# A two-layer conditioned transformer on one core: first modulation rows by a matmul, an early TensorE warm-up, and the attention's h transposed by a DMA

**Profile.** One profiled execution on the slowest core, in us unless ns is written; L12 is line 12 of the kernel. 1 busy time (PEld: TensorE's weight loads), 2 busy tenths in 40 slices (PEclk: granted clock), 3 DMA queues, 4 the chain that ended last, 5 costly groups with the idle time before them and its releaser, 6 DMA issues.

```text
span 327.3 us, 9139 instructions
## 1 busy us (share of the span) xinstructions
PE 290.7 (89%) x3728; PEld 209.9 (64%) x3728; DVE 229.4 (70%) x569; ACT 187.2 (57%) x318; POOL 152.2 (46%) x302
## 2 busy tenths in 40 slices
PE   3358889999999969999989799989899997999995
PEld 0035446677775646677567578676678875768895
DVE  1567876798789565669678867677499888775621
ACT  2226557773375763355685469666574568776540
POOL 5364266865364493644482547211255632025431
PEclk9999969999999978999999689996699999999999
DMA  6551900413009010043000235002253105041011
GB/s 153 164 160 30 245 12 2 120 57 91 1 2 242 12 56 2 0 132 76 21 2 3 56 100 102 2 2 38 61 113 66 56 0 153 16 73 41 3 54 54
DMA packets 24274, 21.06 MB, mean 64 GB/s; under 512 B 1736, under 2 KB 23528, under 8 KB 24232
## 3 DMA queue, kind: packets, MB, share of 16 engines
q1 hardware_dynamic: 24232, 20.48, 24.9%
HBM read 19.18 MB, written 1.29 MB: 63 GB/s over the span
## 4 chain that ended last, share of the span: by engine, by line
PE 71%; DVE 9%; ACT 8%; POOL 5%; DMA 3%; issue 3%; POOLq 0%; SPq 0%; DVEq 0%
PE ps L848 11%; PE ps L837 11%; PE ps L796 11%; PE ps L728 7%; PE ps L821 6%; DVE mx L638 5%; ACT probs L483 4%; PE ps L759 4%; PE ps L754 4%; PE ps L783 4%; PE ps L740 2%; PE ps L804 2%; PE ps L812 2%; PE ps L683 2%; PE ps L768 2%
## 5 line engine op out<-in xcount | busy, mean ns | idle before, releaser
L638 DVE TENSOR_REDUCE mx<-ps 128x8 f32<-128x1024 f32 x64 | 77.3, 1219 | 19.8 <-PE ps L759 19.7
L483 ACT ACTIVATE probs<-ps 128x1024 f32<-128x1024 f32 x64 | 64.7, 1027 | 17.3 <-PE ps L783 17.1
L837 PE MATMUL ps<-hT,w 112*128 112x256 f16 (+1 forms) x320 | 42.0, 278 | 0.5 <-ACT probs L502 0.5
L365 POOL TENSOR_TENSOR x_all<-x_all,gated_x 128x288 f32<-128x288 f32 x32 | 26.0, 816 | 32.9 <-DVE gated_x L607 32.8
L389 POOL TENSOR_SCALAR_AFFINE_SELECT probs<-probs 128x1024 f32<-128x1024 f32 x32 | 35.9, 1141 | 10.4 <-ACT probs L483 10.1
L796 PE MATMUL ps<-probs,v_aug 128*20 128x128 f32 x1024 | 37.8, 300 | 3.0 <-ACT probs L483 2.6
L848 PE MATMUL ps<-w_sb,probs 128*128 128x144 f32 x256 | 37.8, 290 | 0.0
L837 PEld LDWEIGHTS ps<-hT,w 112*128 112x128 f16 (+1 forms) x320 | 30.1, 101 | 8.1 <-ACT probs L502 1.5
L848 PEld LDWEIGHTS ps<-w_sb,probs 128*128 128x128 f32 x256 | 33.4, 190 | 1.5 <-issue 0.6
L796 PEld LDWEIGHTS ps<-probs,v_aug 128*20 128x20 f32 x1024 | 28.5, 109 | 8.7 <-ACT probs L483 4.3
L354 POOL CAST h_cat<-ln 128x288 f16<-128x288 f32 x32 | 14.3, 446 | 35.1 <-DVE ln L586 35.0
(11 more groups left out here) (78 smaller groups left out, 553.1 us busy)
## 6 DMA issues: line engine op xcount, KB each, us to landing
rows<-mod_dram SPq DMA_DIRECT2D x32, 288.0 KB, 4.4
rows<-mod_dram SPq DMA_DIRECT2D x32, 144.0 KB, 3.6
out_dram<-x_all SPq DMA_DIRECT2D x8, 144.0 KB, 2.0
w_sb<-w_fc_dram SPq DMA_DIRECT2D x2, 360.0 KB, 4.5
x_all<-x_dram SPq DMA_DIRECT2D x1, 576.0 KB, 6.5
probs<-w_ada_dram SPq DMA_DIRECT2D x2, 270.0 KB, 3.7
raw<-w_ada_dram SPq DMA_DIRECT2D x2, 270.0 KB, 5.6
raw<-w_main_dram SPq DMA_DIRECT2D x2, 252.0 KB, 5.2
```

The source lines that it names most:

```text
L365: nc.gpsimd.tensor_tensor(x_all[:, r0:r0 + 2, :], x_all[:, r0:r0 + 2, :], gated_x[s][:, :, :], ALU.add).then_inc(x_ok[s], 1)
L483: nc.scalar.activation(probs[s][:, b, j0:j0 + 2, :, :].rearrange("p j g q -> p (j g q)"), ps[s][:, :, :].rearrange("p i k -> p (i k)"), AC ...
L638: nc.vector.tensor_reduce(mx[s][:, b, j0:j0 + 2, :].rearrange("p j g -> p (j g)"), ps[s][:, :, :].rearrange("p i (g k) -> p (i g) k", g=NG ...
L837: last = nc.tensor.matmul(ps[s][0:n_out, k % 2, (m % 2) * TOK:(m % 2 + 1) * TOK], w16[layer][0:rows, wc, w0:w0 + n_out], hT[s][0:rows, hc, :],
```

**Timings so far.**

| | before |
|---|---|
| median of 3 runs | 329.52 us |
| the profiled execution's own time / its span | 329.03 / 327.3 us |
| TensorE matmul busy (PE) | 290.7 us, 89% |
| VectorE / ScalarE / GpSimd busy | 229.4 / 187.2 / 152.2 us |
| PE, share of the chain that ended last | 71% |
| mean granted TensorE clock | 0.952 |

**Reference program.**

```python
mod = silu(c) @ Wa + ba                                  # 16 x 864
sh_msa, sc_msa, g_msa, sh_mlp, sc_mlp, g_mlp = split(mod, 6)
x = x + g_msa * attn(ln(x) * (1 + sc_msa) + sh_msa)      # q, k, v: 144 x 432; softmax; proj 144 x 144
x = x + g_mlp * mlp(ln(x) * (1 + sc_mlp) + sh_mlp)       # 144 x 576, silu or gelu, 576 x 144
```

**Patch.**

- The first turn of each stream no longer reads its shift and scale rows from DRAM: TensorE multiplies a column of the identity, repeated over 128 columns, with mod_f, and VectorE reads the rows from PSUM.
- TensorE does 14 transposes of the identity before its first use, and the first loads are issued in another order.
- In the 12 later turns the attention's h is transposed by one DMA from h_cat to hT, issued by SyncE once the first MLP matmuls of the stream's previous turn have read hT. The first turns and all MLPs still transpose on TensorE. The gate and the MLP rows are still read from DRAM.
- h_cat is laid out as three blocks of 128 columns; the edge block now holds 16 features and lies at rows 64 to 127. ORDER is new.

```diff
-REST = 32
+REST = 16
+EDGE0 = 64
+HI_MAIN, LO_MAIN = 128, 256
+CAT = 3 * 128
...
-        hT = each("hT", [MAIN, 3, TOK], F16)
+        hT = each("hT", [128, 2, 3, T], F16)
...
                 sp.dma_start(c_sb[:, :, :], c_rep).then_inc(c_in, 16)
                 ada(0, 0)
+                batches(0, 0, 2)
                 sp.dma_start(edge_sb[:, :], edge_mask).then_inc(const_in, 16)
-                batches(0, 0, 2)
-                yield
                 stacked(0, 0)
                 yield
+                ada(0, 1)
+                yield
                 batches(1, 2, 8)
                 yield
                 keep(0, 0)
-                yield
-                ada(0, 1)
...
+                    if k == 1 and n > 0:
+                        wait(sp, f_ps[s], at(n, 3, 0))
+                        sp.wait_ge(edge_ok[s], at(n, 4, 2))
+                        sp.wait_ge(norm_ok[s], norm(n, 0, LO))
+                        sp.dma_start(hT[s][:, :, :, :].rearrange("p b c t -> p (b c) t"),
+                                     h_cat[s][:, :, :].rearrange("p b c -> p (b c)"),
+                                     transpose=True).then_inc(h_turned[s], 16)
+                        yield
+                    if k or n:
                         sp.wait_ge(mod_out, 16 * (2 * layer + k + 1))
...
                         sp.dma_start(rows[s][:, :, 0:2 * D], mod_rows(layer, r0, 3 * k * D, 2 * D)).then_inc(rows_in[s], 16)
...
+                def mod_of(k):
+                    return rows[s] if k or n else ps[s]
...
             def startup():
+                pe.wait_ge(ident_ok, 1)
+                for _ in range(14):
+                    nc.tensor.transpose(ps[0][:, 0, 0:128], ident[:, :], ident[:, :])
                 pe.wait_ge(silu_ok, 1)
                 ada(0, 0)
...
+                if n == 0:
+                    pe.wait_ge(mod_ok, 1)
+                    if s == STREAMS - 1:
+                        pe.wait_ge(ada_sb, 2)
+                    for b in range(2):
+                        last = nc.tensor.matmul(ps[s][:, b, 0:2 * D],
+                                                ident[0:MREP, r0 + b:r0 + b + 1].broadcast_to([MREP, 128]),
+                                                mod_f[layer][:, 0:2 * D], start=True, stop=True)
+                    last.then_inc(qkv_ps[s], 1)
+                    yield
...
-                turn_h(0)
-                yield
+                if n == 0:
+                    turn_h(0)
+                    yield
+                    for b in range(2):
+                        pe.wait_ge(turned_sb[s][b], moved(n, H_FIRST))
+                else:
+                    pe.wait_ge(gated_ok[s], at(n, 2, 0))
+                    pe.wait_ge(h_turned[s], 16 * n)
                 pe.wait_ge(w_ok[layer][0], 2)
```

More of the change, by code:

```diff
@@ L32 @@
 VROW = HD + 1
-PAD = 4
-REST = 32
+REST = 16
 MAIN = D - REST
[L39 to L42, removed]
+EDGE0 = 64
+DUP_EDGE, LO_EDGE, HI_EDGE = EDGE0 + REST, EDGE0 + 2 * REST, EDGE0 + 3 * REST
+HI_MAIN, LO_MAIN = 128, 256
+CAT = 3 * 128
 WS = 16.0
@@ L53 @@
 STATS, MEANS, SCALED, NORMED, HI, LO = 2, 4, 6, 8, 9, 10
-H_ATT, QK, Q_MAX, H_MLP = range(4)
+H_FIRST, QK, Q_MAX, H_MLP = range(-1, 3)
 ORDER = {
[L59 to L75, removed]
@@ new lines @@
+    "SP": ("xxxxxxxxx123003x2x4121065445566x754357697770899948787ab76aad9bbba8ddc8a5ec4cfeeb9edcffa38ef698fb"
+           "xbacdccffdd1ee2"),
+    "POOL": ("xx000x2101122x3x1233020130100122211020003111124222344555036436635x643513433455544576575554744499"
+             "9728881966676378957776646677778aaab59b9b9a79ddabdd86b8886caaaa98cdceebbe9bbcffaaeffcbefccbccdded"
+             "23d7eef8eff0fd4dcffcee"),
+    "ACT": ("xxxx000x21x12132000x031213021200210012111122032200013121122234335435x363346545045453453554554343"
+            "6457555644747496966876767678967997799577699666697987778a8a3889999ba8b8ad88aadabaab8a2a888bbbbbad"
+            "bbdaaacbcbb9bededdfddfccececdc7eccefcbcfd4fefe8efcffeecffccddddeafeffef1fcdee"),
@@ new lines @@
+    "DVE": ("xx000x0x021211012320x2103x13213021020201321211323x3x30030010103012201311124212422620445555166246"
+            "4541545335454635463533636736276554754557535456744494549997887875947897979789696898686677066876a7"
+            "9778a7a9a67b98bb999ba79dada9aadabd9ab8b8bdb893b88b8d8aa8dccacaada8dae7dbbdceaebebbbbcabffffccebe"
+            "cece4ef6bcecfdefdfffccfccccceeadcddfdefdeefedff8efefcddfffece"),
+    "PE": ("x01x20003201120123102102002102103211301230230201002013013112211112230220230010131212221432354334"
+           "54305x345653433546456545643564536345455235545546434457555654473446797479679678976679676967896789"
+           "6897797789779769695168996678997778a768a89a8ba98a99a9ab8ab887dba88b8abdabaabaad8aba8a884d8bdbdabb"
+           "bbdbbdbaadcaabcbbbecb8ecedcadefecdedfdcdcefcdefcfcdefcceccfccfcefdfeefeecfbeeffceffcffcdcdddedfe"
+           "ffedfcffeee9"),
@@ L96, in turned @@
 def turned(n, what, b):
-    return at(n, 8, 2 * what + b + 1)
+    return 2 + at(n, 6, 2 * what + b + 1)
 def moved(n, what):
-    return at(n, 4, what + 1)
+    return 1 + at(n, 3, what + 1)
 def wait(eng, sem, value):
@@ L144, in two_layer_kernel @@
         causal = sb("causal", [128, NG, 128], BF16)
-        edge_sb = sb("edge_sb", [3 * EDGE, 1], F32)
+        edge_sb = sb("edge_sb", [128, 1], F32)
         minus_half = sb("minus_half", [128, 2], F32)
@@ L151, in two_layer_kernel @@
         raw_main, raw_edge = raw[:, 0, :], raw[:, 1, :]
-        edge_t = sb("edge_t", [3 * EDGE, COLS], F16)
+        edge_t = sb("edge_t", [128, COLS], F16)
         x_all = sb("x_all", [128, B, D], F32)
@@ L213, in two_layer_kernel @@
         norm_ok, rstd_ok, edge_ok = streams(sem, "norm_ok"), streams(sem, "rstd_ok"), streams(sem, "edge_ok")
-        turned_ps = streams(sem, "turned_ps")
+        turned_ps, h_turned = streams(sem, "turned_ps"), streams(sem, "h_turned")
         turned_sb = [[sem(f"turned_sb{s}{b}") for b in range(2)] for s in range(STREAMS)]
@@ L222, in two_layer_kernel @@
         onT_ps, onT_sb = streams(sem, "onT_ps"), streams(sem, "onT_sb")
-        pj_ps, gated_ok, x_ok = streams(sem, "pj_ps"), streams(sem, "gated_ok"), streams(sem, "x_ok")
-        f_ps, f_sb, y_ps = streams(sem, "f_ps"), streams(sem, "f_sb"), streams(sem, "y_ps")
+        out_ps, gated_ok, x_ok = streams(sem, "out_ps"), streams(sem, "gated_ok"), streams(sem, "x_ok")
+        f_ps, f_sb = streams(sem, "f_ps"), streams(sem, "f_sb")
         y_stored = sem("y_stored")
@@ L255, in startup @@
                 ada(0, 0)
+                batches(0, 0, 2)
                 sp.dma_start(edge_sb[:, :], edge_mask).then_inc(const_in, 16)
-                batches(0, 0, 2)
+                stacked(0, 0)
                 yield
-                stacked(0, 0)
+                ada(0, 1)
                 yield
@@ L292, in turn @@
                 for k in range(2):
-                    sp.wait_ge(mod_out, 16 * (2 * layer + k + 1))
-                    wait(sp, norm_ok[s], norm(n, k - 1, NORMED) if k else norm(n - 1, 1, NORMED))
-                    sp.dma_start(rows[s][:, :, 0:2 * D], mod_rows(layer, r0, 3 * k * D, 2 * D)).then_inc(rows_in[s], 16)
-                    yield
+                    if k == 1 and n > 0:
[7 more added lines that the diff above has]
+                    if k or n:
+                        sp.wait_ge(mod_out, 16 * (2 * layer + k + 1))
+                        wait(sp, norm_ok[s], norm(n, k - 1, NORMED) if k else norm(n - 1, 1, NORMED))
+                        sp.dma_start(rows[s][:, :, 0:2 * D], mod_rows(layer, r0, 3 * k * D, 2 * D)).then_inc(rows_in[s], 16)
+                        yield
                     if t == 2 * STREAMS - 1 and k == 0:
@@ L302, in turn @@
                         yield
+                    if k + n == 0:
+                        sp.wait_ge(mod_out, 16)
                     wait(sp, gated_ok[s], at(n, 2, k))
@@ L351, in high @@
                     pool.wait_ge(norm_ok[s], norm(n, k, NORMED))
-                    wait(pool, turned_ps[s], turned(n, H_ATT, 1) if k else turned(n - 1, H_MLP, 1))
+                    if k and n:
+                        pool.wait_ge(h_turned[s], 16 * n)
+                    elif k or n:
+                        pool.wait_ge(turned_ps[s], turned(n, H_FIRST, 1) if k else turned(n - 1, H_MLP, 1))
                     wait(pool, edge_ok[s], at(n, 4, 2 * k))
@@ L357, in again @@
                     pool.wait_ge(norm_ok[s], norm(n, k, HI))
-                    hi = h_cat[s][:, :, HI_EDGE:HI_MAIN]
-                    nc.gpsimd.tensor_tensor(h_cat[s][:, :, LO_EDGE:2 * EDGE], ln[s][:, :, 0:REST], hi,
+                    hi = h_cat[s][:, :, HI_EDGE:HI_EDGE + REST]
+                    nc.gpsimd.tensor_tensor(h_cat[s][:, :, LO_EDGE:LO_EDGE + REST], ln[s][:, :, 0:REST], hi,
                                             ALU.subtract).then_inc(edge_ok[s], 1)
-                    nc.gpsimd.tensor_copy(h_cat[s][:, :, PAD:EDGE], hi).then_inc(edge_ok[s], 1)
```

(76 more changed lines are left out.)

**Predicted.** The prediction took the kernel to be bound by TensorE, with matmuls filling 89% of the span and idling at the head. Sum: 329.5 - 5 (head) - 4.3 (transposes) - 2 (copies) + 1 (wait) = 319 us, range 310 to 329.

**Outcome.** New time over old: 1.112, so slower.

The changed kernel takes 366.78 us (median of 4 runs) against 330.17 us for the kernel before beside it: ratio 1.112, 95% interval 1.103 to 1.121. It is 36.6 us slower; I had forecast 319 us.

A forecast was written before the change was run, and what follows sets the result against it.

The forecast's parts named there:

- a head 5 us shorter: Head: first QKV starts near 12.7 us instead of 20.05; of these 7.4 us, 5 us were counted as saved.
- transposes and copies worth 6.3 us: Later turns: 12 turns lose 6 transposes each, 4.3 us of TensorE, and PSUM-to-hT copies with their hops, perhaps 2 us.
- 1 us for the transfer's wait: Later turns: QKV waits for the transposing transfer, mostly hidden behind the same stream's MLP work; 1 us charged in all.
- the change of edge rows: Matmuls on h: the new edge rows leave matmul count and columns alone; no cost entered in the sum.
- 4 to 5 us: Later turns: estimated time for one transposed 192 KB transfer to land, from 4.4 us for a 288 KB transfer.
- two picking matmuls at 0.3 us each: Head: two matmuls of 288 columns replace the rows' DRAM trip, about 0.6 us with their start; 5.9 us saved.
- the forecast 12.7: Head: start of the first QKV in us, against 20.05 before, from 5.9 us saved on rows and 1.5 by warming.
- The 4.3 us: Later turns: TensorE time freed by 6 fewer transposes in each of 12 turns, at 0.06 us a step, nearly all on the path.
- The rival that I had named: Later turns: transfers twice as long or queued behind row reads, 12 stalls of 1 us; about 336 us; slower by over 1%: 0.08.

**Why the prediction was wrong.**

I had forecast 319 us, from a head 5 us shorter, transposes and copies worth 6.3 us, and 1 us for the transfer's wait. Measured were 366.78 us against 330.17. The direction was wrong. The main cost stood in the sum at nothing, the wait was priced at a thirteenth of what it cost, and the gains do not show in the time.

1. **The main cause: the edge matmul on 64 rows, which I took to be free.** I wrote that the change of edge rows leaves the matmul count and the columns alone. That is so, and it did not matter. In each group of four matmuls on h, three use 128 rows and the fourth, for the edge block, rows 64 to 127. Before the weight load of the fourth the loads stand still for 0.21 us, and for 0.12 us before the 128-row load behind it; from start to start a group takes 0.646 us instead of 0.442 in the first MLP matmuls and 0.939 instead of 0.744 in the QKV. At 0.2 us each the 80 groups of the MLPs and the 32 of the QKV give an estimate of 22 us. With the edge matmul read over all 128 rows (its first 64 rows of weights are zeros) and nothing else altered, the kernel took 344.58 us, 22.2 us less. The layout put alone into the kernel before took it from 330.34 to 346.71 us, so not all of the 22 us reach the time there. The Trainium skill, page "TensorEngine Tiling (Array Packing)", section "Key Properties", says that changing the tiling mode drains TensorE; it gives no price. The traces fit that, with 0.2 us for a group that goes to 64 rows and back, and with no cost for 65-row or 108-row matmuls among full ones. Whether the 64 rows or their begin at row 64 brings the pause was not tried apart.

2. **The wait for the transposing transfer, which I charged with 1 us, cost 13.0 us.** The time of one transfer was not the error: I had estimated 4 to 5 us, and it landed after 3.5 us in the median, 5.5 at most. The error was that the QKV follows closely on h: at 177.5 us h was ready, its transfer landed at 182.32, and TensorE, with 2.8 us of other work in its order, stood 1.98 us until 182.41. I counted on the second MLP matmuls of the same stream to hide the transfer, but the transfer also waits for the norm of the next pair, and that came last here. The stalls were followed by a lower clock: after that one the granted clock read 0.78 and 0.50 and that turn's QKV took 3.37 us instead of 1.95. With the transfer still issued but not waited for (the QKV multiplies an older h) and the edge matmul on 128 rows, the kernel took 331.56 us instead of 344.58. The page "Advanced Engine Details and Errata" of the Trainium skill, section "X-Bar Transpose (TRN2)", says that transposing transfers are as fast as regular ones. The trace agrees: 3.5 us for 192 KB, beside 3.5 and 4.2 us for the row reads of 144 and 288 KB.

3. **The head gave nothing, where I counted 5 us.** Two reasons show in the trace. I took two picking matmuls at 0.3 us each, from eight records of 432 columns in 3.07 us; but a float32 matmul leaves two records (the 8 picking matmuls left 16), so those eight were four matmuls, and most of the picking ran at half pace as well: four records take 2.1 us for each stream, where I had 0.6. And the first QKV at 17.77 us instead of the forecast 12.7 (20.05 before) did not bring the others forward: the second stream's started at 30.89 us, 23.79 before, and at half pace. Picking is not what held it back: with the rows read from DRAM it started at 29.90. With rows read from DRAM again, the kernel took 344.67 us against 344.58 with the rows picked, both with the edge matmul on 128 rows.

4. **The freed transposes, counted with 6.3 us, do not show.** With the edge matmul on 128 rows, no wait for the transfer and rows from DRAM, the kernel took 331.35 us, the kernel before 330.91. The 4.3 us were a count of work, not a time. The work did go: TensorE's transposes of h fill 11.2 us there instead of 17.0. But by 60 us it shows 351 matmuls and transposes, 484 before, so the trace points to the head. The new order of the work came with the change and was not tried apart, so what took the time back stays open.

The two measured costs make the whole: 22.2 + 13.0 = 35.2 of 36.6 us. The rival that I had named, 336 us from 12 turns that each stall TensorE for 1 us, had the second cost at nearly its size, though not for its reason (transfers twice as long, or queued behind row reads). No rival of mine had the first.

**What to carry to other kernels.**

A matmul's rows are not free just because its time goes by columns: a 64-row matmul set among 128-row matmuls was dearer, by 0.2 us a time, than the same one over 128 rows with zeros, while 65 and 108 rows cost nothing. Look at the weight loads for short idle pieces put down to "issue" at a regular distance, in the kernel before too. Where a wait is put down to "issue", add the time to landing to the issue of the transfer and compare it with the start. Before an on-chip transpose is moved to a transfer, measure how long the result of the norm lies before its first use, not how much other work the stream has; and price a float32 matmul by its records, two for each.

**What was not expected of the hardware.**

- The same 14 transposes at the start did not always bring the full pace. In the profile of the whole change the first four records of the modulation matmuls took 1.61 us behind them; in that of the kernel with the edge matmul on 128 rows, whose start is the same, 3.04 us, as with no warm begin at all.
- The granted clock of the head can't be read from the records alone. Over the stretch from 8 to 42 us they read 0.50 after the change and 1.00 without the 14 transposes, yet there too the second modulation matmuls took 3.06 us, twice the time of those at full clock. So at the start of a trace a reading of 1.00 does not show full clock; the pace of the matmuls decides.
